# A mixture-of-experts kernel: the first weights on another queue, and the first tile's matmuls in another order

### What does this kernel compute?

```python
# x: (2, 1024, 256); gate, up: (256, 1024); down: (1024, 256)
def _gemma_mlp(x, gate_w, up_w, down_w):
    g = jnp.einsum('bsh,hi->bsi', x, gate_w)
    u = jnp.einsum('bsh,hi->bsi', x, up_w)
    return jnp.einsum('bsi,ih->bsh', jax.nn.gelu(g, approximate=True) * u, down_w)

rw = jax.nn.softmax(router_logits, axis=-1)      # router_logits = cond_8
w, sel = jax.lax.top_k(rw, 2)                    # normalized into dense_w
out = sum_e dense_w[:, e] * _gemma_mlp(x, skill_gate[e], skill_up[e], skill_down[e])
out = out + _gemma_mlp(x, shared_gate, shared_up, shared_down)
# then, on hidden = out, one routed expert e of eight:
h = gelu(hidden @ W1[e] + b1[e])
x + hidden + 0.3 * ((h @ W2[e] + b2[e]) @ Wo + bo)
```

### What does the change do?

The loads of the first chunk's gate and up move from SyncE's queue to ScalarE's, ahead of the load of `cond_8`. SyncE loads x's second half (t=0) right after the first. Tile 0's twelve matmuls are issued in the order high by high, weight remainder by x high, weight high by x remainder (for up the last two are swapped), each behind the semaphores of its own operands. The transposes of x's second half come after tile 0 instead of before it. The warm-up is ten matmuls into a bank of `turn`, where it was eight into `acc`, and two short ones follow the first transposes.

```diff
--- before.py
+++ after.py
@@ -306,10 +306,9 @@
                         if piece != "d" and C - SLOTS in pair_chunk_no:
                             sp.wait_ge(w_summed, 3 * pair_chunk_no[C - SLOTS] + 3)
                         sp.wait_ge(split[piece], count(C - SLOTS, piece))
-                    sp.dma_start(w_raw[:, s, i * KH:(i + 1) * KH, :],
-                                 src.rearrange("(k p) n -> p k n", p=P)).then_inc(w_loaded[s][i], 16)
-                    if C == 0 and i == 0:
-                        load_x(0, 0)
+                    if C or piece == "d":
+                        sp.dma_start(w_raw[:, s, i * KH:(i + 1) * KH, :],
+                                     src.rearrange("(k p) n -> p k n", p=P)).then_inc(w_loaded[s][i], 16)
 
             def load_x(b, t):
                 sp.dma_start(xo[:, b, t * TH:(t + 1) * TH, :],
@@ -319,6 +318,7 @@
                 load_chunk(chunk_no(b, 0, c), shared_gate, shared_up, shared_down)
 
             load_x(0, 1)
+            load_x(0, 0)
             for c in range(CHUNKS):
                 load_shared(0, c)
             sp.wait_ge(routed, 1)
@@ -453,6 +453,9 @@
                 sc.wait_ge(gate1_done, n + 1)
                 gelu((b, j, i), 1, gate1)
 
+            for i, w in enumerate((shared_gate, shared_up)):
+                sc.dma_start(w_raw[:, 0, i * KH:(i + 1) * KH, :],
+                             w[:, 0:CW].rearrange("(k p) n -> p k n", p=P)).then_inc(w_loaded[0][i], 16)
             sc.dma_start(logit[:, :, :], cond_8.partition_broadcast(P)).then_inc(cond_loaded, 16)
             sc.wait_ge(route_neg, 1)
             for b in range(B):
@@ -1042,11 +1045,44 @@
                     pe.matmul(acc[:, t, m, 0:columns], zeros[:, 0:P], zeros[:, 0:columns], start=True,
                               stop=False, skip_group_check=True)
 
+            def spin(columns, times):
+
+                for _ in range(times):
+                    pe.matmul(turn[:, 3, 0:columns], zeros[:, 0:P], zeros[:, 0:columns], start=True,
+                              stop=True, skip_group_check=True)
+
+            def first_tile():
+
+                for part, bank, piece, done in ((G0, 0, "g", gate_done), (PR3, 1, "u", up_done)):
+                    terms = [w_term(0, part + k, 0, 2 + k) for k in range(KH)]
+                    if piece == "u":
+                        pe.wait_ge(hi_done["u"], 1)
+                    else:
+                        pe.wait_ge(first_hi_done, 1)
+                    for k, (wh, wl, xh, xl) in enumerate(terms):
+                        pe.wait_ge(x_hi_done, k + 1)
+                        pe.matmul(turn[:, bank, :], wh, xh, start=k == 0, stop=False, skip_group_check=True)
+                    if piece == "g":
+                        pe.wait_ge(split["g"], 1)
+                        for wh, wl, xh, xl in terms:
+                            pe.matmul(turn[:, bank, :], wl, xh, start=False, stop=False, skip_group_check=True)
+                    for k, (wh, wl, xh, xl) in enumerate(terms):
+                        pe.wait_ge(x_split, k + 1)
+                        last = pe.matmul(turn[:, bank, :], wh, xl, start=False, stop=piece == "g" and k == KH - 1,
+                                         skip_group_check=True)
+                    if piece == "u":
+                        pe.wait_ge(split["u"], 1)
+                        for k, (wh, wl, xh, xl) in enumerate(terms):
+                            last = pe.matmul(turn[:, bank, :], wl, xh, start=False, stop=k == KH - 1,
+                                             skip_group_check=True)
+                    last.then_inc(done, 1)
+
             pe.wait_ge(zeros_ready, 1)
-            for _ in range(WARM):
-                clear(1, HALF)
+            spin(HALF, 10)
             pe.wait_ge(ident_ready, 1)
             turn_x(0, 1)
+            spin(CW, 2)
+            first_tile()
             turn_x(0, 0)
             for b in range(B):
                 waiting = []
@@ -1056,8 +1092,9 @@
                             pe.wait_ge(x_split, 4 * b + KH * (n // 2 + 1))
                         if c == 0 and b and n < 2:
                             pe.wait_ge(out_ready, 4 * b - 2 + 2 * n)
-                        tile_gate(b, 0, i, t)
-                        tile_up(b, 0, i, t)
+                        if b or c or n:
+                            tile_gate(b, 0, i, t)
+                            tile_up(b, 0, i, t)
                         if c == 0 and n == 2:
                             pe.wait_ge(x_summed, 4 * b + 4)
                             clear(1)
```

### What does the profiler show before the change?

One profiled execution on the slowest core, in us unless ns is written; L12 is line 12 of the kernel. 1 busy time (PEld: TensorE's weight loads), 2 busy tenths in 40 slices (PEclk: granted clock), 3 DMA queues, 4 the chain that ended last, 5 costly groups with the idle time before them and its releaser, 6 DMA issues.

```text
span 449.6 us, 6344 instructions
## 1 busy us (share of the span) xinstructions
PE 436.4 (97%) x2054; PEld 360.2 (80%) x2054; DVE 332.5 (74%) x558; ACT 273.5 (61%) x472; POOL 11.2 (2%) x22
## 2 busy tenths in 40 slices
PE   7998999999999999999999999999999999999997
PEld 4786888888888878768897888888888887887796
DVE  4886888888888664378988788888888867436882
ACT  4656686768676743646645776667666766337450
POOL 3600000000000000000000000000000000000000
PEclk9999999999999999999999999999999999999999
DMA  7512111211121520050051111211121110004002
GB/s 254 139 51 62 50 45 50 69 51 45 50 69 48 162 72 23 2 105 0 3 170 64 47 48 47 71 47 49 47 71 47 47 48 0 1 0 89 19 0 95
DMA packets 34896, 26.51 MB, mean 59 GB/s; under 512 B 11344, under 2 KB 34128, under 8 KB 34864
## 3 DMA queue, kind: packets, MB, share of 16 engines
q1 hardware_dynamic: 34208, 25.44, 19.5%
q0 software_dynamic: 512, 0.66, 0.5%
q10 hardware_dynamic: 144, 0.01, 0.0%
HBM read 24.00 MB, written 2.10 MB: 58 GB/s over the span
## 4 chain that ended last, share of the span: by engine, by line
PE 83%; DVE 9%; ACT 4%; issue 2%; DMA 1%; SPq 0%; ACTq 0%; DVEq 0%
PE turn L908 55%; PE acc L908 27%; DVE h L626 2%; DMA w_raw<-in_L_cond_shared_up_dram 1%; DVE h_lo L636 1%; ACT act L539 1%; DVE h_lo L847 1%; ACT L509 1%; DVE f_lo L864 1%; DVE fold_lo L874 1%; DVE f_lo L837 1%; ACT f_hi L548 0%; DVE b_terms L702 0%; PE acc L1001 0%; PE acc L1036 0%
## 5 line engine op out<-in xcount | busy, mean ns | idle before, releaser
L908 PE MATMUL turn<-xT_hi,w_lo 128*128 128x512 f32 x350 | 137.5, 393 | 3.0 <-DVE xT_lo L617 2.5
L908 PE MATMUL turn<-xT_hi,w_hi 128*128 128x512 f32 x350 | 136.3, 389 | 0.0
L908 PE MATMUL turn<-xT_lo,w_hi 128*128 128x512 f32 x350 | 136.3, 389 | 0.0
L429 ACT ACTIVATE h_hi<-h 128x512 fp32r<-128x512 f32 x96 | 60.4, 629 | 57.6 <-DVE h L626 57.5
L636 DVE TENSOR_TENSOR h_lo<-h,h_hi 128x512 fp32r<-128x512 f32 x96 | 66.3, 691 | 20.2 <-ACT h_hi L429 18.3
L908 PEld LDWEIGHTS turn<-xT_hi,w_lo 128*128 128x128 f32 x350 | 65.7, 188 | 19.0 <-DVE xT_lo L617 3.3
L908 PE MATMUL acc<-h_hi,w_lo 128*128 128x512 f32 x192 | 75.3, 392 | 1.7 <-DVE h_lo L636 1.5
L908 PEld LDWEIGHTS turn<-xT_hi,w_hi 128*128 128x128 f32 x350 | 65.7, 188 | 13.8
L908 PEld LDWEIGHTS turn<-xT_lo,w_hi 128*128 128x128 f32 x350 | 65.7, 188 | 13.3
L908 PE MATMUL acc<-h_lo,w_hi 128*128 128x512 f32 x192 | 74.7, 389 | 0.0
L908 PE MATMUL acc<-h_hi,w_hi 128*128 128x512 f32 x192 | 74.7, 389 | 0.0
(11 more groups left out here) (128 smaller groups left out, 461.4 us busy)
## 6 DMA issues: line engine op xcount, KB each, us to landing
w_raw<-n_L_cond_skill_gate_dram SPq DMA_DIRECT2D x16, 256.0 KB, 2.9
w_raw<-in_L_cond_skill_up_dram SPq DMA_DIRECT2D x16, 256.0 KB, 2.9
w_raw<-n_L_cond_skill_down_dram SPq DMA_DIRECT2D x16, 256.0 KB, 2.7
xo<-in_x_dram SPq DMA_DIRECT2D x4, 512.0 KB, 5.0
w_raw<-_L_cond_shared_gate_dram SPq DMA_DIRECT2D x8, 256.0 KB, 4.2
w_raw<-in_L_cond_shared_up_dram SPq DMA_DIRECT2D x8, 256.0 KB, 4.3
w_raw<-_L_cond_shared_down_dram SPq DMA_DIRECT2D x8, 256.0 KB, 4.0
out_dram<-xo SPq DMA_DIRECT2D x8, 256.0 KB, 2.2
```

Source lines behind the costliest of these rows:

```text
L429: sc.activation(h_hi[:, m % RING, :], h32[:, m % 2, :], ACT.Copy).then_inc(h_hi_done, 1)
L908: ins = pe.matmul(o, l, r, start=start and i == 0, stop=stop and i == len(passes) - 1, skip_group_check=True)
```

### How fast was the old version?

| | |
|---|---|
| median of three runs | 451.85 us (451.54 to 452.83) |
| profiled execution | 451.42 us, span 449.6 us |
| TensorE matmul busy | 436.4 us (97%) |
| VectorE busy | 332.5 us (74%) |
| ScalarE busy | 273.5 us (61%) |

### Faster or slower?

New time over old: 1.0154, so slower.

| | before | after |
|---|---|---|
| median | 452.05 us (four runs) | 459.20 us (four runs, 458.01 to 459.90) |
| ratio after / before | | 1.0154, interval 1.0128 to 1.0180 |
| profiled span | 449.6 us | 457.4 us |
| TensorE matmul busy | 436.4 us | 440.0 us |

The changed kernel is 7.15 us slower by the medians, more than twice what was forecast (2.85 us over 451.85), and outside the range.

A forecast was written before the change was run, and what follows sets the result against it. TensorE, 97% of the span, sets the end, but its second clear waits on the ScalarE and VectorE chain; moving the clear to about 21 us sums to +2.8 us, 0.3 us allowed off: 454.7 us, range 453.2 to 456.0.

The forecast's parts named there:

- a shift of the clear reaches the end: TensorE's second clear waits for a gapless ScalarE and VectorE chain, until 17.86 us; shifting it should reach the kernel's end.
- both mechanisms: Cond behind gate and up delays x's first rounding; x's second half, turned only after tile 0, is rounded 3.1 us later.
- the landing of cond: Gate, up and x's first half, 1 MB, land near 7.1 us, cond hardly before; x first rounded near 8.2 us.
- tile 0 at the full clock: First matmul about 8.8 us, gate product waiting until 10.3, six up matmuls at 0.23 us each; ends near 11.7 us.
- The prediction's sum: Start of the kernel: the second clear moves to about 21 us, +2.8 us in all, nothing paying it back later.
- The 0.3 us: Allowance within the +2.8 us for earlier landing and smaller gaps on the way to the clear.
- The way to the other side: Cond slips past the weights, tile 0 ends by about 9 us; time about 451.5 us or just below; faster 0.04.

### Why was the prediction right in direction and wrong in size?

**The main cause.** The kernel became 7.15 us slower because ScalarE's rounding of x's second half, which starts the chain to TensorE's second clear (of the banks that held the turned x), moved from 9.14 to 16.31 us. Two things delay it, in series: the small load of the condition row, cond, now stands behind the gate and up weights and gates ScalarE's first rounding of x (10.47 us instead of 6.39); and x's second half is turned only after tile 0 has ended. With both put back, and all else of the change kept, the kernel took 451.63 us. With the late turns alone it took 454.64 us, with the late cond alone 453.98 us, with both 459.20 us: 3.01 and 2.35 us alone and 7.57 us together, against the 451.63 us. Most of the 2.21 us that only both have is a half clock of TensorE behind the wait that they open.

**Right: a shift of the clear reaches the end.** The prediction said that the clear waits for a gapless chain of ScalarE and VectorE, and that a shift of it would reach the end. The clear came 7.85 us later and the span grew by 7.8 us. The chain carried 7.18 us of that: its last sum began at 24.30 us instead of 17.12. For the last 0.67 us the chain was no longer the bound. The clear came 1.41 us after that begin instead of 0.74, because TensorE's own third tile, at half clock, ended later than the sums.

**Right: both mechanisms.** It named cond behind the weights and the turns behind tile 0, and said that TensorE would not pay them back.

**Wrong: the landing of cond.** The prediction put gate, up and x's first half, 1 MB, at about 7.1 us, cond hardly before, and the first rounding of x near 8.2 us. Up landed near 8.0 us, cond at 9.32 us, and the rounding came at 10.47 us: 2.3 us missed. The step counted the bytes that stand ahead of cond, but left out x's second half and the weights behind it, which SyncE issues at once on the other queue, and it put cond's own lag behind up at nothing. With SyncE's later loads held until cond had landed, up landed near 6.2 us, cond at 6.32 us, and the rounding began at 7.22 us. Which of those loads held cond, and how, stays open.

**Wrong: tile 0 at the full clock.** The prediction gave tile 0 about 2.9 us (8.8 to 11.7 us). It took 4.5 us (11.20 to 15.67), because TensorE was idle from 7.28 to 11.20 us and its granted clock was then 0.50. The third tile, after a further wait of 1.85 us, ran mostly at half clock as well and took 4.57 us instead of 2.72. With 18 dummy matmuls filling the first gap the clock stayed at 1.00 under both tiles, tile 0 took 3.12 us, the clear came 2.31 us earlier (2.02 us of it from the clock, the rest from an earlier start), and the kernel took 457.42 us. The prediction's sum has no term for an idle TensorE ahead of tile 0, nor for the clock behind it, and its miss on cond made the gap longer: with the turns put back ahead of tile 0, TensorE waited 1.90 us there instead of 3.91, and the clock stayed at 1.00.

**The sum.** The forecast put the first matmul at 8.8 us and the clear at about 21. Measured against it, the first matmul came 2.4 us later, which is the late cond; tile 0 took 1.57 us longer, mostly the clock; the turns until the rounding took 0.04 us longer; and from the rounding to the clear it was 9.40 us instead of the old 8.72, 0.68 us for the third tile. That makes 4.69 us, and 25.7 us for the clear; 25.71 us were measured. The 0.3 us that the prediction took off for earlier landing and smaller gaps did not come. The way to the other side, in which tile 0 would end by about 9 us, did not come about. Even with cond first tile 0 ended near 11.3 us: TensorE waited until 9.2 us for remainders that VectorE makes one after another, and seven matmuls were left.

### What carries over to other kernels?

A load of 8 KB that ScalarE and VectorE both wait for belongs ahead of the large ones in its queue: issued first, it landed in 3.4 to 3.5 us beside the other queue's loads. Issued third, its landing was set by the traffic of the other queue too, not only by what stood before it in its own. Work moved behind a tile "because it isn't needed yet" should be followed to its consumers on the other engines; here the turns fed an in-order chain that was the critical one. And where a change opens an idle gap on TensorE, the half clock after it is a cost of its own, which here made two delays of 5.4 us together into 7.6.

### What did the runs show of the hardware?

- A transfer of 8 KB issued third on ScalarE's queue landed 7.48 us after issue with SyncE's loads beside it, 4.48 us with them held back, and 3.4 to 3.5 us after issue when it was issued first.
- An idle wait of 3.91 us on TensorE was followed by a granted clock of 0.50; waits of 1.90 and 1.85 us left it at 1.00 in the kernels with the turns or cond put back, and so did one of 1.85 us in the kernel with 18 dummy matmuls. The same 1.85 us wait was followed by 0.59 in the changed kernel. With SyncE's loads held back, the clock was also low there (0.63 from 18 to 22 us) with no wait before it longer than 1.86 us. Why it fell in some runs and not in others was not settled.
